# Attention groups in bodies, against attention as one stream of steps

## The edit

The bodies are replaced by one stream of 234 steps, unrolled on every engine, after a first step that holds the projections of group 0. Six steps belong to a sequence: the three units of the first attention of sequence q stand in turn with the three of the second attention of sequence q-3. Each step also takes one of the 20 projection products of the next group (or one of its two transposes), and the parts of single sequences at fixed distances from their first step (the table AFTER): output projection, transposes, projections of the second attention, its output projection, gate and routing, the last in five stages over five steps. LayerNorms are done for each sequence in the stream instead of for a group of four at the end of a body, and the two LayerNorms that follow each other (n1 and y) are both taken from one set of statistics of h_res. All products that are not units share two PSUM banks instead of four. q, k and v of the first attention, h_in, rows and posi get a second buffer; q2, k2 and v2 have one for each of two sequences in place of one for the group. The projections of q2 and k2 are eight products of 96 columns for a sequence instead of eight of 384 columns for a group. In the diff, "..." stands for lines left out.

```diff
...
-LAG_T, LAG_PV, LAG_PROJ = 3, 4, 6
...
-def units_of(n):
-    a, b, _, _ = parts_of(n)
-    return [(kind, g, u) for g in range(G) for u in range(UN) for kind, on in (("a", a), ("b", b)) if on]
-def posts_of(n, step):
-    units, found = units_of(n), []
-    for lag in (LAG_PROJ + 1, LAG_PROJ):
-        k = step - lag
-        if 0 <= k < len(units) and units[k][2] == UN - 1:
-            kind, g, _ = units[k]
-            if lag == LAG_PROJ:
-                found += [("zT", g, 0), ("zT", g, 1)] if kind == "a" else [("z2T", g)]
-            else:
-                found += [("wo", g)] if kind == "a" else [("pj", g)]
...
-def front_of(n):
-    a, b, c, _ = parts_of(n)
-    part = {"q": a, "k": a, "v": a, "yT": b, "q2": b, "k2": b, "v2": b, "h2T": c, "gate": c, "rank": c}
-    f = [(w, k) for k in range(PAIRS) for w in ("q", "k")]
-    f += [("v", 0, 0), ("v", 0, 1), ("h2T", 0), ("v", 1, 0), ("h2T", 1), ("v", 1, 1), ("yT", 0), ("v", 2, 0), ("yT", 1), ("v", 2, 1),
-          ("gate",), ("v", 3, 0), ("q2", 0), ("k2", 0), ("v", 3, 1), ("q2", 1), ("rank",), ("k2", 1), ("v2", 0), ("v2", 1)]
-    return [label for label in f if part[label[0]]]
...
+LAG_T, LAG_PV = 3, 4
+LAG_B = 3
+PER = 2 * UN
+ROUND = G * PER
+AFTER = {"zT": 9, "wo": 11, "yT": 13, "qk2": 14, "v2": 16, "z2T": 28, "pj": 30, "h2T": 33}
+NORM1, NORM3 = AFTER["wo"] + 1, AFTER["pj"] + 1
+GATE = PER * (G - 1) + AFTER["h2T"] + 1
+EX, RANK, SCATTER = GATE + 2, GATE + 4, GATE + 6
+RES, STATS0, NORM0 = 2, 14, 19
+STEPS = PER * (B - G) + SCATTER + TOPK * G
+def unit_at(t):
+    i, place = divmod(t, PER)
+    u, second = divmod(place, 2)
+    q = i - LAG_B * second
+    return ("ab"[second], q, u) if t >= 0 and 0 <= q < B else None
+UNITS = {unit_at(t): t for t in range(STEPS) if unit_at(t)}
+ORDER = {unit: k for k, unit in enumerate(UNITS)}
+def seq_at(t, after):
+    q, rest = divmod(t - after, PER)
+    return q if rest == 0 and 0 <= q < B else None
...
+def projections(n):
+    return [(w, n, c) for c in range(PAIRS) for w in "qk"] + [("v", n, g, h) for g in range(G) for h in range(2)]
+def fills_of(t):
+    if t < 0:
+        return projections(0)
+    n, place = divmod(t, ROUND)
+    wide = []
+    if n + 1 < NG:
+        if place < 2:
+            wide = [("nT", n + 1, place)]
+        elif place < 2 + len(projections(0)):
+            wide = [projections(n + 1)[place - 2]]
+    own = []
+    for what, after in AFTER.items():
+        q = seq_at(t, after)
+        if q is not None:
+            own += [(what, q, 0), (what, q, 1)] if what == "zT" else [(what, q)]
+    for what, after in (("gate", GATE), ("rank", RANK)):
+        n, rest = group_at(t, after)
+        if n is not None and rest == 0:
+            own += [(what, n)]
+    return own[:1] + wide + own[1:]
+FILLS = {label: k for k, label in enumerate([("nT", 0, 0), ("nT", 0, 1)] + [label for t in range(-1, STEPS) for label in fills_of(t)])}
...
+        rows = sb("rows", [SL, 2, TOPK, G, ROW])
...
-        g_bank = banks[0:2] + z_bank
+        g_bank = banks[0:2]
...
-        def attn_bodies(eng, body):
-            for n in range(FIRST_FULL + 1):
-                body(Body(n, n))
-            with eng.Fori(FIRST_FULL + 1, LAST_FULL + 1) as i:
-                body(Body(FIRST_FULL, i))
-            for n in range(LAST_FULL + 1, NG + 2):
-                body(Body(n, n))
+        def attn_steps(step):
+            for at in range(-1, STEPS):
+                step(at)
...
@@ the program of GpSimd @@
...
-            def body(b):
-                if b.has_n:
-                    power(0, b.i + 1)
...
-                if b.has_a:
-                    power(1, b.i)
-                if b.has_b:
-                    power(3, b.i - 1)
-                if b.has_a:
-                    power(2, b.i)
...
+                q = seq_at(t, AFTER["wo"])
+                if q is not None:
+                    power("ln1", ln1, (slice(None), q % 2), 2, q + 1)
+                q = seq_at(t, AFTER["pj"])
+                if q is not None:
+                    power("ln3", ln3, (slice(None), q % 2, slice(0, 1)), 1, q + 1)
...
+                q = seq_at(t, NORM1)
+                if q is not None:
+                    pool.wait_ge(s["ln1_n"], q + 1)
+                    if q >= G:
+                        evacuated(pool, "pj", q - G)
+                    pool.tensor_tensor(n1_pb[:, q % G], n1[:, q % 2], pb_row[:], ALU.add).then_inc(s["n1pb_ready"], 1)
+                q = seq_at(t, NORM3)
+                if q is not None:
+                    n, g = divmod(q, G)
+                    evacuated(pool, "pj", q)
+                    at_least(pool, s[f"r_stored{n % 2}"], n // 2 * 16)
+                    pool.tensor_tensor(r_out[:, n % 2, g], x2[:, q % 2], h_res[:, q % (2 * G)], ALU.add).then_inc(s["r_ready"], 1)
+                    pool.wait_ge(s["ln3_norm"], q + 1)
+                    at_least(pool, s[f"scattered{n % 2}"], n // 2 * (16 * TOPK * G))
+                    pool.tensor_copy(rows[:, n % 2, 1, g, 0:D], rows[:, n % 2, 0, g, 0:D]).then_inc(s["rows_copied"], 1)
...
@@ the program of VectorE @@
-            def body(b):
-                if b.has_c:
-                    for pair in range(2):
-                        affine_copy(*filled(dve, b, "h2T", pair), pair, h2T, g2col, b2col)
-                if b.has_b:
-                    for pair in range(2):
-                        affine_copy(*filled(dve, b, "yT", pair), pair, yT, g1col, b1col)
-                if b.has_c:
-                    route(b)
-                elif b.has_n:
-                    next_stats(b)
-                for step in range(b.steps):
...
-                if b.has_a:
-                    evacuated(dve, b, "wo", G - 1)
-                    stats_of(1, b.i, h_res)
-                if b.has_b:
-                    evacuated(dve, b, "pj", G - 1)
-                    stats_of(3, b.i - 1, x2)
-                if b.has_a:
-                    at_least(dve, s["n1pb_ready"], b.i)
-                    normalise(1, b.i, n1, h_res)
-                    dve.wait_ge(s["ln1_norm"], (b.i + 1) * G)
-                    stats_of(2, b.i, n1)
...
+            def stats(name, ln, src, q):
+                dve.bn_stats(ln["stats"][:, q % 2], src).then_inc(s[f"{name}_stats"], 1)
+                dve.wait_ge(s[f"{name}_stats"], q + 1)
+                dve.bn_aggr(ln["mv"][:, q % 2], ln["stats"][:, q % 2]).then_inc(s[f"{name}_mv"], 1)
+                dve.wait_ge(s[f"{name}_mv"], q + 1)
+            def normalise(ln, q, which, dst, src):
+                return dve.tensor_scalar(dst, src, ln["mv"][:, q % 2, 0:1], ln["rstd"][:, q % 2, which:which + 1], ALU.subtract, ALU.mult)
+            def step(t):
...
+                unit = unit_at(t)
+                if unit:
+                    k = ORDER[unit]
+                    dve.wait_ge(s["score_done"], k + 1)
+                    at_least(dve, s["et_done"], k - 3)
+                    dve.tensor_tensor(score[:, k % 4].rearrange("p (r j) t -> p r (j t)", r=2), s_pair[0:SL, :, 0:2 * SL],
+                                      (causal if unit[0] == "a" else padded)[:].rearrange("p (r j) t -> p r (j t)", r=2), ALU.add).then_inc(s["score_out"], 1)
+                    dve.wait_ge(s["score_out"], k + 1)
+                    dve.tensor_reduce(smax[:, k % 4], score[:, k % 4], AX.X, ALU.max).then_inc(s["smax_done"], 1)
+                q = seq_at(t, NORM1)
+                if q is not None:
+                    dve.wait_ge(s["ln1_rstd"], q + 1)
+                    normalise(ln1, q, 1, y0[:, q % 2], h_res[:, q % (2 * G)]).then_inc(s["ln1_y"], 1)
+                    at_least(dve, s["n1pb_ready"], q - 1)
+                    normalise(ln1, q, 0, n1[:, q % 2], h_res[:, q % (2 * G)]).then_inc(s["ln1_n"], 1)
+                q = seq_at(t, NORM3)
+                if q is not None:
+                    n, g = divmod(q, G)
+                    dve.wait_ge(s["ln3_rstd"], q + 1)
+                    at_least(dve, s[f"scattered{n % 2}"], n // 2 * (16 * TOPK * G))
+                    at_least(dve, s["rows_copied"], q - 2 * G + 1)
+                    normalise(ln3, q, 0, rows[:, n % 2, 0, g, 0:D], x2[:, q % 2]).then_inc(s["ln3_norm"], 1)
+                unit = unit_at(t - LAG_PV)
+                if unit:
+                    kind, q, u = unit
+                    k = ORDER[unit]
...
+                    dve.wait_ge(s["pv_done"], k + 1)
+                    dve.reciprocal(zinv[:, k % 2], z[:, :, w]).then_inc(s["zinv_done"], 1)
+                    dve.wait_ge(s["zinv_done"], k + 1)
+                    dst = (z1 if kind == "a" else z2)[:, q % 2, u * UH * w:(u + 1) * UH * w].rearrange("p (h e) -> p h e", h=UH)
+                    dve.tensor_tensor(dst, z[:, :, 0:w], zinv[:, k % 2].unsqueeze(2).broadcast_to([SL, UH, w]), ALU.mult).then_inc(s["z_out"], 1)
+                for label in fills_of(t):
+                    what, q = label[0], label[1]
+                    if what == "nT":
+                        bank, free = filled(dve, *label)
```

(205 more changed lines are left out.)

517 lines of the change are left out of this document (190 added, 327 removed).

## What the kernel has to compute

```python
x = img_and_text_rows                              # (32, 93, 192)
h = x + attn(layernorm(x), W_Q, W_K, W_V, W_O)     # causal, 12 heads of 64
n1 = layernorm(h)
y = layernorm(n1) * ln1_g + ln1_b
q, k, v = split_heads(y @ qkv_w)                   # 12 heads of 16
x2 = n1 + softmax(q @ k.T * 16**-0.5) @ v @ proj_w + proj_b
h2 = layernorm(x2) * ln2_g + ln2_b
wts, sel = top_k(h2 @ gate_w + gate_b, 2)          # route to 2 of 8 experts
```

## Baseline

| what | value |
|---|---|
| time, median of 3 runs | 1347.15 us (1340.83 to 1353.72) |
| the profiled execution: its time, its span | 1336.44 us, 1334.7 us |
| TensorE matmul busy | 1155.4 us (87%) |
| VectorE, ScalarE, GpSimd busy | 741.4, 472.9, 440.5 us (56%, 35%, 33%) |
| mean granted TensorE clock | 0.85 of full speed |
| share of TensorE in the chain that ended last | 78% |

### One profiled run, no edit

The page is one execution under the profiler, slowest core; times in us unless marked ns, Lnnn a source line. Parts: engine busy times, 40 slices in busy tenths (PEclk is TensorE's granted clock), DMA queues, the critical chain, the costliest instruction groups (busy, mean ns, idle before and its releaser), DMA issues.

```text
span 1334.7 us, 25788 instructions
## 1 busy us (share of the span) xinstructions
PE 1155.4 (87%) x8581; PEld 1049.6 (79%) x8581; DVE 741.4 (56%) x2073; ACT 472.9 (35%) x1019; POOL 440.5 (33%) x475
## 2 busy tenths in 40 slices
PE   1767999999999999999999999997952899999991
PEld 1656888988888888898798798795841799999990
DVE  4287344565565565665665665566541455555554
ACT  0433434344344244344344344342301333333330
POOL 5450212233533532632632632532622112212220
PEclk9877889699599599699699689787655999999995
DMA  8501000000000000000000000000007711111128
GB/s 180 97 24 43 10 1 9 1 4 15 19 2 18 19 2 18 18 0 18 18 0 18 18 0 10 18 2 9 19 12 195 194 35 41 39 41 39 41 80 239
DMA packets 62948, 52.26 MB, mean 39 GB/s; under 512 B 29071, under 2 KB 57220, under 8 KB 62869
## 3 DMA queue, kind: packets, MB, share of 16 engines
q1 hardware_dynamic: 42003, 35.90, 10.8%
q0 software_dynamic: 11024, 12.83, 3.7%
q10 hardware_dynamic: 9842, 2.57, 1.0%
HBM read 32.69 MB, written 18.48 MB: 38 GB/s over the span
## 4 chain that ended last, share of the span: by engine, by line
PE 78%; DVE 7%; DMA 6%; issue 4%; ACT 2%; ACTq 1%; POOL 1%; DVEq 1%; SPq 0%; POOLq 0%
PE bank L1371 13%; PE bank L1499 12%; PE s_pair L1551 9%; PE bank L1485 8%; PE bank L1563 6%; PE bank L1519 6%; PE s_pair L1417 5%; PE s_pair L1413 4%; PE bank L1462 3%; DMA y_d<-y_row,xt 2%; PE bank L1522 2%; PE bank L1468 2%; PE bank L1364 1%; PE bank L1509 1%; DVE score L1167 1%
## 5 line engine op out<-in xcount | busy, mean ns | idle before, releaser
L749 POOL TENSOR_TENSOR score<-score,smax 96x384 f32<-96x384 f32 x192 | 158.5, 827 | 278.8 <-DVE smax L1170 277.1
L1499 PE MATMUL bank<-v,eT 96*96 96x65 f32 (+1 forms) x1536 | 197.1, 275 | 0.0
L1499 PEld LDWEIGHTS bank<-v,eT 96*96 96x96 f32 x1536 | 193.2, 209 | 0.3
L917 ACT COPY eT<-bank 96x384 f32<-96x384 f32 x192 | 91.3, 475 | 228.8 <-PE bank L1485 228.7
L1551 PE MATMUL s_pair<-xT,w_now 96*128 96x128 f32 (+1 forms) x1296 | 156.5, 277 | 3.3 <-DVE w_now L484 1.8
L1551 PEld LDWEIGHTS s_pair<-xT,w_now 96*128 96x128 f32 (+1 forms) x1296 | 154.6, 194 | 3.9 <-DVE xT L1261 3.9
L803 POOL DMA_INDIRECT y_d<-y_row,xt x54 | 51.9, 961 | 242.5 <-DVE y_row L1284 242.5
L1485 PE MATMUL bank<-ident,score 96*96 96x96 f32 x768 | 127.5, 301 | 3.7 <-ACT score L921 3.7
L1563 PE MATMUL bank<-w_now,hidT 128*128 128x192 f32 x648 | 115.3, 328 | 0.0
L1170 DVE TENSOR_REDUCE smax<-score 96x4 f32<-96x384 f32 x192 | 105.5, 549 | 6.6
L921 ACT ACTIVATE score<-score 96x384 f32<-96x384 f32 x192 | 100.3, 522 | 19.7 <-POOL score L749 19.3
(11 more groups left out here) (238 smaller groups left out, 2065.6 us busy)
## 6 DMA issues: line engine op xcount, KB each, us to landing
experts_w<-in_L_ffn_w SPq DMA_DIRECT2D x16, 576.0 KB
xt<-xs_d SPq DMA_DIRECT2D x54, 97.0 KB, 1.9
r_d<-h_keep SPq DMA_DIRECT2D x8, 279.0 KB
txt_d<-txt_h SPq DMA_DIRECT2D x22, 84.0 KB, 1.7
h_in<-txt_d SPq DMA_DIRECT2D x8, 231.0 KB
last_r<-r_d SPq DMA_DIRECT2D x3, 576.0 KB, 6.7
last_ya<-y_d SPq DMA_DIRECT2D x3, 576.0 KB, 8.7
last_yb<-y_d SPq DMA_DIRECT2D x3, 576.0 KB, 7.3
```

The lines of the kernel that those rows point to most:

```text
L749: pool.tensor_tensor(score[:, at], score[:, at], smax[:, at].unsqueeze(2).broadcast_to([SL, UH, SL]), ALU.subtract).then_inc(s["shifted"], 1)
L917: act.copy(eT[:, k % 2, :], t_bank[k % 2][0:SL, 0:UH * SL]).then_inc(s["et_out"], 1)
L1499: ins = pe.matmul(z_bank[k % 2][0:SL, h * w:(h + 1) * w], eT[:, k % 2, at * SL:(at + 1) * SL], v[:, g, u * UH + h, :], start=True, stop=True)
```

## On the chip

Run time went up by 5.3%.

The changed kernel is slower: 1413.45 us median (1409.8 to 1427.19) against 1343.99 us (1339.26 to 1353.72) for the kernel before on the same chip, a ratio of 1.0526 with a 95% interval of 1.043 to 1.0622.

A forecast was written before the change was run, and what follows sets the result against it. TensorE was taken as the bound. Seven full bodies saving 91 us and the tail 28, less about 7 for the longer start-up, sum to 112 us saved: 1235 us predicted, 8 times in 10 between 1205 and 1275.

The forecast's parts named there:

- TensorE bounds the part: Where the change acts, TensorE was taken as the bound, on the chain of waits almost without a break; one body 102.1 us.
- The length of a group at full clock: One group of four sequences in the stream was put at 89 us, 13 saved in each of seven full bodies.
- 85 us of matmuls at full clock: TensorE work of one body, left after lost clock time and border gaps are taken from 102.1 us.
- 12 us for the clock: Time each body was said to lose at half clock, after its front, when units run with nothing beside them.
- 5 us of gaps at the body's borders: Gaps at the two borders of each body, put at about 5 us and taken off its length.
- spreading the projections keeps the clock at 1.00: Projections spread over the units' steps were to end each body's dip to clock 0.50, about 12 us lost.
- waits in steps with a LayerNorm or a routing stage: In-order waits in the stream's steps that were to cost some time, within the 89 us put for a group.
- The seven bodies: Seven full bodies, each to save 13 us as a group of the stream, 91 us in all.
- The tail: Second attention of the last group running alone, 73.6 us; put at 45 with three sequences left, 28 saved.
- The start-up: First 18 steps of the stream, with only one kind of unit; longer, giving back about 7 us of the gain.
- The other side: Short waits in every step hold clock 0.50 for most of the stream: group about 120 us, kernel 1470; slower by over 1%: 0.04.

## Afterwards

### Why the prediction was wrong

The prediction was 1235 us, a gain of 112 us; the kernel took 1413.45 us.

**The main cause of the outcome is the granted clock.** In each group TensorE now waits twice for VectorE, 0.90 us and 1.46 us, and each wait is followed by 27.3 us at a granted clock of 0.50. The kernel before had one such stretch in a group. The additional half-clock time, 151.1 us, accounts for 75.6 of the 79.5 us between the two profiled spans. With 8 and 12 spare transposes, whose results nobody reads, put into those two waits, and nothing else changed, the kernel took 1294.21 us in place of 1413.45.

**That TensorE bounds the part: right. The length of a group at full clock: right in part by luck.** I took 85 us of matmuls at full clock and put a group at 89 us with the waits. Measured without the lost halves: 88.8 us after the change. But the kernel before has 88.75 us by the same count. The 85 us had been got by taking off 12 us for the clock, which loses 13.65 us (half of 27.3), and 5 us of gaps at the body's borders, which the stream was to save. There was no such 5 us: TensorE was idle for 4.42 us in a whole body, 2.3 us of it in three waits behind the front, and is idle for 4.15 us in a group now. The idle time was spread, not removed, and the 4 us added for waits made up for what had been taken off too much.

**That spreading the projections keeps the clock at 1.00: wrong, and this step decided.** I read the fall of the clock as something that belongs to the end of a body's front, where units run with nothing beside them, and expected its 12 us to be saved. What preceded it there was three waits of TensorE for VectorE, of 0.74 to 0.82 us each, and the stream has longer ones: LayerNorms and routing now share steps with the units. I had named the waits in steps with a LayerNorm or a routing stage and priced them at their own length, 4 us for a group. The two that matter last 2.4 us together; what the clock loses behind them is 27.3 us a group. The seven bodies were to give 91 us back. Instead a group went from 102.4 to 116.1 us.

That the three waits bring the clock down in the kernel before is not shown. With spare transposes put before the products that waited, it took 1338.83 us against 1340.73. In the body looked at, TensorE then waited 0.34, 0.70 and 1.22 us at other products, and the clock still fell.

**The routing stage.** Moving the routing stages 3 to 5 alone, two steps later, so that they are away from the LayerNorm steps, took 66.6 us off the changed kernel (1346.88 us) and one of the two half-clock stretches from each group. In the kernel before, the same operations ran in the front (in one body at 632.6 us), beside wide products, and TensorE had no idle time of 0.3 us or more in that front (607.6 to 640.0 us). They also got longer: a running sum took 163 ns in the median before and 452 ns after, where the second and third of each three run beside additions on GpSimd. That is 0.65 us more (461 + 516 - 2 x 163 ns) in front of the wait of 1.46 us. In the kernel with the stages moved they took 162 ns again, so moving them took away both the work and this delay; which of the two decided was not separated.

**The LayerNorm step.** Moving the transpose of the next group's rows out of the step with two LayerNorms changed nothing (1421.08 us). With the routing stages moved, moving the second output projection one step on as well gave 1335.71 us, level with the kernel before. Each time a wait (of 1.36 and 1.43 us) came back at the next product that needed VectorE. This points to the amount of in-order VectorE work in these steps, not to one product, but no run took that work away. The half-clock stretch behind it was never removed by a move, only by filling the wait.

**The tail: half right.** From the last scores of the first attention to the last gate product took 91.6 us before (897.7 to 989.3) and takes 76.3 us now (990.4 to 1066.7), 15 us less where I expected 28. It runs mostly at half clock, as before: the granted clock of these stretches is 0.65 before and 0.61 now.

**The start-up.** It was to give back 7 us and was not measured alone. From the first to the last scores of the first attention, groups and start-up together, took 746.3 us and takes 834.8, 88.5 us more, where the prediction comes to 84 less.

**The other side was named, with too small a chance.** "Short waits in every step keep the granted clock at 0.50", 1470 us, stood beside a chance of 0.04 for anything slower by over 1%. The mechanism is this one, but two waits in a group were enough, not one in every step, and they brought the group to 116.1 us where that side had 120.

### What to carry to other kernels

When TensorE is the bound and its clock can fall, price each wait by what follows it, not by its length: here 27.3 us were lost behind 2.4 us of waiting in each group. Interleaving moves serial VectorE work from places where TensorE has its own work to places where TensorE depends on it; add up the in-order VectorE work of the fullest step, not of the group. Compare two traces by the span less half of the half-clock time: it showed in one line that the restructuring had changed almost nothing else (1134.5 against 1138.4 us). When waits are filled with spare work, look in the new trace whether they have only moved: in the changed kernel filling took 119 us off, in the kernel before it moved the waits and gained nothing.

### What the runs showed of the hardware

In the groups from 381.9 to 846.2 us of the changed kernel the clock fell 1.1 to 2.3 us after single waits of 0.90 us and 1.46 us and then stayed at 0.50 for 27.3 us although TensorE was busy for 26.6 to 27.1 us of it. The Trainium skill, page "TensorE: Matmul & The Clock Gate", section "A second HAM failure mode: psum-queue depth-cycling", tells of a kernel in which frequent short idle times between groups of matmuls make the clock go back and forth between its two levels; this case's traces agree, two falls in a group of 116.1 us, though here single waits were enough. Not every wait did it. In the kernel before, a wait of 0.81 us in front of the wide products (up to 607.6 us) was followed by 32 us at full clock, up to the next waits. With the two waits of the changed kernel filled, waits of 0.42 and 0.50 us remained in each group: in one of three groups the clock stayed at 1.00, in the others it fell 2.5 and 2.8 us after the wait of 0.50 us and came back after 6.8 and 3.4 us.

Short VectorE operations took up to three times as long beside additions on GpSimd (517 against 163 ns). The rows of the three running sums by their line (min, median, max ns, first and last start us), of the kernel before and, second, of the kernel after:

```profile
L1120 DVE TENSOR_TENSOR rt_before<-rt_before,rt_sel x24: 161/163/166, 322.0 to 993.2; 96x8 f32<-96x8 f32 x24
```

```profile
L1101 DVE TENSOR_TENSOR rt_before<-rt_before,rt_sel x24: 161/452/517, 351.6 to 1070.6; 96x8 f32<-96x8 f32 x24
```

And of the changed kernel with the routing stages 3 to 5 two steps later:

```profile
L1102 DVE TENSOR_TENSOR rt_before<-rt_before,rt_sel x24: 161/162/165, 355.5 to 1003.7; 96x8 f32<-96x8 f32 x24
```

The work is the same 96x8 sum. In the changed kernel the two of 461 and 516 ns (from 467.76 us) run while GpSimd adds rows of 96x192 (from 467.61 and 468.16 us); in the kernel before, and with the stages moved, no addition on GpSimd runs beside them. The Trainium skill, page "GPSIMD Engine Reference", section "Specifications", says that GpSimd's SBUF interfaces are shared with VectorE and that instructions with two SBUF inputs contend; the rows agree: moved away from GpSimd's additions, the sums took 162 ns again. That the shared interface is the reason is the page's account; no run here shows it alone.
